# Layer norms on ScalarE, two pairs of sums on VectorE and a second stage in three parts, in a one-core transformer block

### What does this kernel compute?

```python
mod = (silu(c) @ wmod).reshape(1, 6, 1, -1)
sa, ca, ga, sb, cb, gb = (mod[:, i] for i in range(6))
ga, gb = ((2 * (g >= 0) - 1) * jnp.maximum(jnp.abs(g), 0.25) for g in (ga, gb))
h = layernorm(x) * (1 + ca) + sa                # (x - mean) / sqrt(var + 1e-5)
x = x + ga * attention(h)                       # rotary, causal softmax, 4-bit weights
h = layernorm(x) * (1 + cb) + sb
probs = softmax(h @ W_router.T)                 # 8 experts
p, idx = top_k(probs, 2); p = p / p.sum()
combine = einsum('nk,nke->ne', p, one_hot(idx, 8))
hw = einsum('nd,erd->ner', h, A) * combine[:, :, None]
x = x + gb * (h @ W_base.T + b_base + 2.0 * einsum('ner,eor->no', hw, B))
```

### What was edited?

The last step of both layer norms goes from VectorE to ScalarE: an activation with a scale (inverse deviation) and a bias (minus mean times inverse deviation). The bias takes two small new operations, a negation beside the variance and a "shift" on ScalarE. In the last group the last two pairs, not only the last, are added by VectorE alone, without ScalarE's scaling and GpSimd's adds. The second stage works in three parts of 4, 2 and 2 tiles rather than two of 4, and the product of the router's share and the expert columns stays in PSUM. Costs in the task list and all weights of the scheduler (LEAD from 1 to 16.5, the FAVOUR tables) have other values, so the order of instructions differs in all groups.

```diff
-HALVES = (0, 1)
+SOON, DIRECT = 3, PAIRS - 2
+SPAN = ((0, 4), (4, 2), (6, 2))
+def part_of(t):
+    return max(c for c, (start, _) in enumerate(SPAN) if POS[t] >= start)
+HALVES = (0, 1, 2)
...
-        work.add("dve", 0.42, "normed", t, n, [("deviation", t, n, 0)] + [("turn", 5, 5, 0)] * n)
+        work.add("act", 0.2, "shift", t, n, [("deviation", t, n, 0)])
+        work.add("act", 0.6, "normed", t, n, [("shift", t, n, 0)] + [("turn", 5, 5, 0)] * n)
...
-        free = [("lora_mix", HALVES[i - 1], 0, 0)] if i else [("max", *HEADS[-1], 0)]
+        free = [("lora_low", c - 1, 0, 0)] if i else [("max", *HEADS[-1], 0)]
...
-    for u, (h, c) in enumerate(OUTS):
-        if c:
-            del work[LAST, "sum", PAIRS - 1, u]
+    for p in range(DIRECT, PAIRS):
+        for u, (h, c) in enumerate(OUTS):
+            if c:
+                del work[LAST, "sum", p, u]
+                work[LAST, "add", p, u] = ("dve", 0.82, ...)
...
-NEAR, LATE, SETTLE = 0.45, 0.085, 37.2
-PREFERENCE, LEAD = 5.7, 1
+NEAR, LATE, SETTLE = 0.45, 0.085, 28.7
+PREFERENCE, LEAD = 5.2, 16.5
...
-    router_ps, lora_bank = ring[:, 2, :], [ring[:, 2, :], out_ps[1][:, :]]
+    router_ps, lora_bank = ring[:, 2, :], [ring[:, 2, :], ring[:, 2, :], out_ps[1][:, :]]
...
+    def shift(t, n):
+        act.wait_ge(ln_rstd, ln(t, n))
+        act.wait_ge(ln_var, 2 * ln(t, n))
+        act.activation(stats[:, t, 5:6], stats[:, t, 4:5], ACT.Copy, scale=stats[:, t, 3:4]).then_inc(ln_shift, 1)
+    def normed(t, n):
+        act.wait_ge(ln_shift, ln(t, n))
+        if n == 1:
+            act.wait_ge(pt_filled, bank_t(LAST, 5, 5))
+        act.activation(x_in[:, t, :], ln_src[n][:, place(t, n), :], ACT.Identity, bias=stats[:, t, 5:6],
+                       scale=stats[:, t, 3:4]).then_inc(ln_normed, 1)
...
-    def normed(t, n):
-        dve.tensor_scalar(x_in[:, t, :], ln_src[n][:, place(t, n), :], stats[:, t, 0:1], stats[:, t, 3:4],
-                          ALU.subtract, ALU.mult).then_inc(ln_normed, 1)
...
-    dve.scalar_tensor_tensor(mix, lora_bank[half(c) - 1], SCALING, mix, ALU.mult, ALU.mult).then_inc(lora_mixed, 1)
+    dve.scalar_tensor_tensor(scaled_, scaled_, SCALING, mix_all[:, tokens(c)], ALU.mult, ALU.mult).then_inc(lora_mixed, 1)
```

More of the change, by code:

```diff
@@ L202, in layernorm_tasks @@
     for i, t in enumerate(tiles):
[L203 to L206, removed]
-        work.add("dve", 0.42, "normed", t, n, [("deviation", t, n, 0)] + [("turn", 5, 5, 0)] * n)
+        work.add("dve", 0.68, "stats", t, n, ready(t), arrival(i))
+        work.add("dve", 0.15, "aggregate", t, n, [("stats", t, n, 0)])
+        work.add(*(("dve", 0.3) if n else ("pool", 0.45)), "variance", t, n, [("aggregate", t, n, 0)])
+        work.add("pool", 0.65, "deviation", t, n, [("variance", t, n, 0)])
+        work.add("act", 0.2, "shift", t, n, [("deviation", t, n, 0)])
+        work.add("act", 0.6, "normed", t, n, [("shift", t, n, 0)] + [("turn", 5, 5, 0)] * n)
 def second_layernorm_tasks(work):
@@ L234, in first_layernorm_tasks @@
         work.add("act", 0.67, "x_high", kt, 1, [("columns", 0, kt, 0), ("turn_x", ST - 1, 0, 0)])
-        work.add("dve", 0.7, "x_full", kt, 0, [("x_high", kt, 1, 0)])
-        work.add("dve", 0.6, "x_low_a", kt, 0, [("x_high", kt, 0, 0)])
-        work.add("pool", 1.27, "x_low_b", kt, 0, [("x_high", kt, 1, 0), ("x_full", kt, 0, 0)])
+        work.add("dve", 0.8, "x_full", kt, 0, [("x_high", kt, 1, 0)])
+        work.add("dve", 0.72, "x_low_a", kt, 0, [("x_high", kt, 0, 0)])
+        work.add("pool", 1.45, "x_low_b", kt, 0, [("x_high", kt, 1, 0), ("x_full", kt, 0, 0)])
 def low_on_pool(j):
@@ L278, in program_tasks @@
             arrival = MOD_ARRIVAL + 1.3 * c if b == 0 else 28.0 + 1.3 * c if b == 1 else 0
-            table.add("dve", 1.22, "columns", b, c, [("silu_rows" if b else "silu_copy", b > 0, 0, 0)] + [("columns", b - 1, c, 0)] * (b > 0), arrival)
-    table.add("dve", 0.6, "gate_sign", 0, 0, [("columns", 2, KT - 1, 0)])
+            table.add("dve", 1.5 if b else 1.9, "columns", b, c, [("silu_rows" if b else "silu_copy", b > 0, 0, 0)] + [("columns", b - 1, c, 0)] * (b > 0), arrival)
+    table.add("dve", 2.2, "gate_sign", 0, 0, [("columns", 2, KT - 1, 0)])
     for j in range(PROJ):
         for part in range(2):
-            table.add("dve", 0.5, "w_scaled", j, part, [("w_low", 0, 0, 0)] * (j == PROJ - 1), CODES_ARRIVAL[j])
+            table.add("dve", 0.68, "w_scaled", j, part, [("w_low", 0, 0, 0)] * (j == PROJ - 1), CODES_ARRIVAL[j])
         table.add("act", 0.54, "w_high", j, 0, [("w_scaled", j, 1, 0)])
-        table.add(*(("pool", 1.4) if low_on_pool(j) else ("dve", 0.9)), "w_low", j, 0, [("w_high", j, 0, 0)])
+        table.add(*(("pool", 1.1) if low_on_pool(j) else ("dve", 1.3)), "w_low", j, 0, [("w_high", j, 0, 0)])
     more(0, table)
@@ L350, in program_tasks @@
         p = i // 2
-        table.add("pe", 0.44, "acc_turn", t, 0, [("add", p, len(OUTS) - 2, 0), ("sum" if p < PAIRS - 1 else "add", p, len(OUTS) - 1, 0), ("low", *KEYS[ACC_TURN[p] - 1], 0)])
+        table.add("pe", 0.44, "acc_turn", t, 0, [("add", p, len(OUTS) - 2, 0), ("sum" if p < DIRECT else "add", p, len(OUTS) - 1, 0), ("low", *KEYS[ACC_TURN[p] - 1], 0)])
         table.add("dve", 0.62, "mix_add", t, 0, [("acc_turn", t, 0, 0), ("rot_sum", REP, 1, 0)]
@@ L363, in program_tasks @@
     for i, c in enumerate(HALVES):
-        h = [("h_low", t, 1, 0) for t in ORDER if POS[t] // 4 == c]
-        free = [("lora_mix", HALVES[i - 1], 0, 0)] if i else [("max", *HEADS[-1], 0)]
+        h = [("h_low", t, 1, 0) for t in ORDER if part_of(t) == c]
+        n = SPAN[c][1]
+        free = [("lora_low", c - 1, 0, 0)] if i else [("max", *HEADS[-1], 0)]
         for kt in range(KT):
-            table.add("pe", 0.66, "router", c, kt, h + free + [("low_ffn", KT - 1, 0, 0)])
-        table.add("act", 0.7, "logits_copy", c, 0, [("router", c, KT - 1, 0)])
@@ L369, in program_tasks @@
[L369 to L375, removed]
@@ L376, in program_tasks @@
-        table.add("act", 0.6, "spread_copy", c, 0, [("spread", c, 0, 0)])
+            table.add("pe", 0.172 * n, "router", c, kt, h + free + [("low_ffn", KT - 1, 0, 0)])
+        table.add("act", 0.12 + 0.12 * n, "logits_copy", c, 0, [("router", c, KT - 1, 0)])
+        table.add("pe", 0.1 * n, "logits_turn", c, 0, [("logits_copy", c, 0, 0)])
+        table.add("dve", 1.75, "top_in", c, 0, [("logits_turn", c, 0, 0)])
+        table.add("act", 0.25, "top_exp", c, 0, [("top_in", c, 0, 0)])
+        table.add("dve", 2.3, "top", c, 0, [("top_exp", c, 0, 0)] + [("mix_turn", c - 1, 0, 0)] * (i > 0))
@@ L377, in program_tasks @@
+        table.add("pe", 0.12 * n, "mix_turn", c, 0, [("top", c, 0, 0)])
+        table.add("act", 0.12 + 0.12 * n, "mix_copy", c, 0, [("mix_turn", c, 0, 0)])
+        table.add("pe", 0.26 * n, "spread", c, 0, [("mix_copy", c, 0, 0)])
+        table.add("act", 0.12 + 0.12 * n, "spread_copy", c, 0, [("spread", c, 0, 0)])
         for kt in range(KT):
-            table.add("pe", 0.66, "lora", c, kt, [("router", c, KT - 1, 0), ("acc_turn", ORDER[-1], 0, 0) if i else ("spread_copy", c, 0, 0)])
-        table.add("dve", 0.62, "lora_mix", c, 0, [("lora", c, KT - 1, 0), ("spread_copy", c, 0, 0)])
@@ L380, in program_tasks @@
-        table.add("act", 0.55, "lora_high", c, 0, [("lora_mix", c, 0, 0)])
-        table.add("dve", 0.62, "lora_low", c, 0, [("lora_high", c, 0, 0)])
+            table.add("pe", 0.172 * n, "lora", c, kt, [("router", c, KT - 1, 0), ("acc_turn", ORDER[-1], 0, 0) if c == len(SPAN) - 1 else ("spread_copy", c, 0, 0)])
+        table.add("dve", 0.14 + 0.14 * n, "lora_mix", c, 0, [("lora", c, KT - 1, 0), ("spread_copy", c, 0, 0)])
+        table.add("act", 0.12 + 0.12 * n, "lora_high", c, 0, [("lora_mix", c, 0, 0)])
@@ L382, in program_tasks @@
+        table.add("dve", 0.14 + 0.14 * n, "lora_low", c, 0, [("lora_high", c, 0, 0)])
     for i, t in enumerate(DENSE):
@@ L392, in program_tasks @@
         if i < SOON:
-            table.add("dve", 0.6, "early", t, 0, [("dense", t, KT - 1, 0), ("bias", t, 0, 0)])
+            table.add("dve", 0.69, "early", t, 0, [("dense", t, KT - 1, 0), ("bias", t, 0, 0)])
             room = [("final", DENSE[i - 1], 0, 0) if i else ("early", DENSE[SOON - 1], 0, 0)]
-        table.add("pe", 0.65, "experts", t, 0, room + [("lora_low", POS[t] // 4, 0, 0), ("b_low", 0, 0, 0)])
-        table.add("dve", 0.6, "final", t, 0, [("experts", t, 0, 0), ("bias", t, 0, 0)])
-    for u, (h, c) in enumerate(OUTS):
-        if c:
-            del work[LAST, "sum", PAIRS - 1, u]
-            names = [x for x in work[LAST, "add", PAIRS - 1, u][2] if x[1] != "sum"]
-            work[LAST, "add", PAIRS - 1, u] = ("dve", 0.78, names + [(LAST - 1, "sum", PAIRS - 1, len(OUTS) - 1)], 0.0)
+        table.add("pe", 0.65, "experts", t, 0, room + [("lora_low", part_of(t), 0, 0), ("b_low", 0, 0, 0)])
+        table.add("dve", 0.69, "final", t, 0, [("experts", t, 0, 0), ("bias", t, 0, 0)])
+    for p in range(DIRECT, PAIRS):
```

(131 more changed lines are left out.)

27 lines of the change are left out of this document (1 added, 26 removed), and 17 rows, old and new, of the table TILE_FAVOUR.

### What did one profiled run look like?

The page is one execution under the profiler, slowest core; times in us unless marked ns, Lnnn a source line. Parts: engine busy times, 40 slices in busy tenths (PEclk is TensorE's granted clock), DMA queues, the critical chain, the costliest instruction groups (busy, mean ns, idle before and its releaser), DMA issues.

```text
span 968.9 us, 17564 instructions
## 1 busy us (share of the span) xinstructions
PE 933.2 (96%) x5380; PEld 799.5 (83%) x5380; DVE 883.5 (91%) x2142; ACT 730.1 (75%) x1532; POOL 762.1 (79%) x731
## 2 busy tenths in 40 slices
PE   5898999999999999999999999999999999999797
PEld 3676888898888988898888888898889888987675
DVE  7978999999999999899999999999989999888763
ACT  3565898788987887889877887789778898778421
POOL 5574789768996899789996899689977899568730
PEclk8899999999999999999999999999999999999998
DMA  9431100101010100101010101010010001102011
GB/s 323 141 116 49 45 1 1 56 1 55 1 35 22 39 17 18 40 22 35 1 46 11 55 1 34 23 37 19 2 55 12 12 2 67 55 22 79 1 44 44
DMA packets 20877, 39.73 MB, mean 41 GB/s; under 512 B 3240, under 2 KB 6704, under 8 KB 20784
## 3 DMA queue, kind: packets, MB, share of 16 engines
q1 hardware_dynamic: 20784, 38.60, 12.4%
HBM read 36.50 MB, written 2.10 MB: 40 GB/s over the span
## 4 chain that ended last, share of the span: by engine, by line
PE 57%; POOL 17%; DVE 13%; issue 7%; ACT 4%; DMA 0%; POOLq 0%; SPq 0%; DVEq 0%; ACTq 0%
PE ring L1716 9%; PE bank L1752 8%; PE bank L1630 5%; PE bank L1631 5%; PE bank L1632 5%; PE ring L1736 4%; PE ring L1737 4%; PE ring L1738 4%; POOL acc L1028 4%; POOL q_lo L983 4%; PE bank L1775 4%; PE bank L1776 3%; POOL prob L1035 3%; DVE prob L1481 2%; POOL proj_f L990 2%
## 5 line engine op out<-in xcount | busy, mean ns | idle before, releaser
L1035 POOL TENSOR_SCALAR prob<-prob,inv_sum 128x1024 f32<-128x1024 f32 (+7 forms) x256 | 201.4, 793 | 98.9 <-DVE inv_sum L1442 95.2
L1189 ACT ACTIVATE prob<-prob,neg_max 128x1024 f32<-128x1024 f32 (+7 forms) x256 | 197.6, 774 | 61.6 <-DVE neg_max L1481 60.3
L1488 DVE TENSOR_TENSOR pt_lo<-bank,pt_hi 128x512 fp32r<-128x512 f32 x288 | 196.9, 684 | 12.6 <-ACT pt_hi L1084 11.2
L1084 ACT ACTIVATE pt_hi<-bank 128x512 fp32r<-128x512 f32 x288 | 170.1, 595 | 49.9 <-PE bank L1632 29.8
L1752 PE MATMUL bank<-ident,prob 128*128 128x128 f32 x1152 | 168.6, 273 | 4.1 <-DVE pt_lo L1488 2.8
L1752 PEld LDWEIGHTS bank<-ident,prob 128*128 128x128 f32 x1152 | 137.6, 141 | 33.8 <-DVE pt_lo L1488 7.4
L1481 DVE CUSTOM_DVE_ANT_0 prob<-ring,mask 128x512 f32<-128x512 f32 (+5 forms) x256 | 135.4, 531 | 5.8 <-PE ring L1738 5.5
L1736 PE MATMUL ring<-k_hi,q_hi 128*128 128x512 f32 (+5 forms) x384 | 137.5, 358 | 2.4 <-DVE neg_max L1481 2.4
L1716 PE MATMUL ring<-h_hi,w_hi 128*128 128x512 f32 x336 | 138.4, 412 | 0.4 <-DVE proj_f L1417 0.4
L1775 PE MATMUL bank<-ctx_hi,wo_codes 128*128 128x256 f32 x512 | 131.7, 286 | 1.1 <-DVE acc L1461 0.4
L1716 PE MATMUL ring<-h_lo,w_hi 128*128 128x512 f32 x336 | 132.3, 394 | 0.0
(11 more groups left out here) (197 smaller groups left out, 2161.0 us busy)
## 6 DMA issues: line engine op xcount, KB each, us to landing
w_int<-in_qkv_w SPq DMA_DIRECT2D x28, 384.0 KB, 3.0
w_int<-in_o_w SPq DMA_DIRECT2D x32, 256.0 KB, 2.6
acc<-in_mod_t SPq DMA_DIRECT2D x12, 512.0 KB, 5.8
prob<-in_hid SPq DMA_DIRECT2D x4, 512.0 KB, 5.0
out_x<-acc SPq DMA_DIRECT2D x8, 256.0 KB, 2.0
prob<-in_first_s SPq DMA_DIRECT2D x5, 256.0 KB, 8.9
cos_s<-in_hid SPq DMA_DIRECT2D x4, 256.0 KB, 2.8
sin_s<-in_hid SPq DMA_DIRECT2D x4, 256.0 KB, 3.8
```

Source lines behind the costliest of these rows:

```text
L1035: ins = pool.tensor_scalar(probs(t, g), probs(t, g), inv_sum[:, u:u + 1], 1.0, ALU.mult, ALU.mult)
L1084: act.activation(dst, src, ACT.Copy).then_inc(done, 1)
L1189: ins = act.activation(probs(t, h + i), probs(t, h + i), ACT.Exp, bias=neg_max[:, u:u + 1], scale=-1.0, accum_out=row_sum[:, u:u + 1])
L1488: dve.tensor_tensor(pt_lo[:, u, :], pt_ps[u][:, :], f32(pt_hi[:, u, :]), ALU.subtract).then_inc(pt_lo_done, 1)
```

### How long did it take before?

| What | Before |
|---|---|
| time, median of 3 runs | 972.59 us (963.41 to 973.09) |
| time of the profiled execution | 970.74 us |
| its span in the profile | 968.9 us |
| TensorE busy (PE) | 933.2 us, 96% |
| VectorE busy (DVE) | 883.5 us, 91% |
| ScalarE busy (ACT) | 730.1 us, 75% |
| GpSimd busy (POOL) | 762.1 us, 79% |
| chain that ended last | PE 57%, POOL 17%, DVE 13%, issue 7%, ACT 4% |

### Did it help?

The edit hardly moved the run time (+0.35%).

The kernel after takes 968.32 us (median of 20 runs, 967.62 to 971.52), the kernel before in the same batch 965.13 us (20 runs, 962.85 to 973.09): a ratio of 1.0035, 95% interval [1.0021, 1.005], so the change made it slower by about a third of a per cent. The times of the kernel before fall into two clusters, 963 to 967 us and 969 to 973 us, and two of the three runs behind the 972.59 us shown above lay in the slower one.

The account below looks back on a forecast made before the run. The prediction took TensorE to bound the middle, with gains only at the two ends where it waits. Its terms, 3 + 5 + 2 + 2.5 - 2 = 10.5 us off 972.6, gave 962 us, range 953 to 971.

Parts of the forecast that it names:

- the middle, put at zero: Middle 750 us, bound by TensorE: nothing takes work off it there, order drawn anew, so zero, give or take 5 us.
- the end, put at 7.5 us of gain: End of the run: 5 us from VectorE's hold-up, 2 from GpSimd adds, 2.5 from smaller parts, less 2 for new work.
- 5 us from VectorE's hold-up: TensorE's wait from 900 to 920 us: the operation held up on VectorE moves to ScalarE, giving back some 5 us.
- The start, 3 us: First 40 us: eight normalised tiles of 0.53 us leave VectorE's chain, about 4.2 us, counted as 3 us of gain.
- Parts of two tiles, 2.5 us: Close of the run: with a last part of two tiles, half of twelve closing matmuls come earlier, 2.5 us of gain.
- the sums, 2 us: Last group: GpSimd adds ahead of the sums' transposes go for the next to last pair, shortening their chain by perhaps 2 us.
- The strongest way to the other side: Middle: redrawn order leaves TensorE 2% more gaps, 15 us, ending near 983 us if the ends also disappoint; slower had 0.08.

### Why was the prediction wrong?

The forecast was 10.5 us faster; the kernel became about 3 us slower (968.3 against 965.1 us). The main cause is the order of instructions that the scheduler draws, from its new weights and costs, for the middle of the run, where no operation was changed: a group of heads takes 106.9 us in place of 105.7 us, and groups 1 to 6 together 641.9 in place of 635.8 us. With the old order put back there and all else left as changed, the groups again took 105.7 us and the kernel 965.0 us in place of 968.5. With the new order in the old kernel's middle they took 106.9 us. Two steps of the forecast failed: the middle, put at zero, cost 6.1 us and made the kernel slower; and the end, put at 7.5 us of gain, lost 1.3 us, since 5 of the 7.5 rested on a wait that a second traced execution of the kernel before did not have. So even the old middle gave no 10.5 us: with it the kernel was 1.2 us shorter than the kernel before (966.2 us beside it). By stretch, from one traced execution of each kernel, that of the kernel before being the second (spans 962.4 and 965.9 us):

| Stretch | Before | After | Difference | Forecast |
|---|---|---|---|---|
| to the end of group 0 | 138.1 us | 134.2 us | -3.9 us | -3 us |
| groups 1 to 6 | 635.8 us | 641.9 us | +6.1 us | 0, give or take 5 |
| group 7 and the rest | 188.5 us | 189.8 us | +1.3 us | -7.5 us |
| sum | 962.4 us | 965.9 us | +3.5 us | -10.5 us |

The 968.3 us lie inside the stated 953 to 971 us, but that is luck: the forecast starts from 972.6 us, 7.5 us above the median that 20 runs of the kernel before gave, and from that median the same sum ends at 954.6 us.

**The middle, put at zero since nothing takes work off TensorE there.** This is the step that made the kernel slower. TensorE's busy share there (635.15 of 635.80 us before, 99.9%) was read as a bound that an order cannot move. It does say that there is next to no idle time to win back, but not that an order can add none. Here are four groups of heads as one stretch, before (second execution) and after; first the length, then TensorE's busy time:

```profile
242.40:665.40 423.00, 422.55 (x2513) 368.59 (x2512) 406.64 (x982) 349.50 (x737) 366.62 (x345) 1.00 0.09 26
```

```profile
243.10:670.60 427.50, 424.38 (x2514) 368.02 (x2513) 409.81 (x981) 349.71 (x737) 364.26 (x345) 1.00 0.09 26
```

The four groups take 4.5 us more, 1.1 us each. TensorE is idle for 3.1 us of the 427.5, where it was idle for 0.45 of the 423.0. Most of that stands ahead of the projection (the product whose rows on h_hi and w_hi follow). Before, second execution:

```profile
L1716 PE MATMUL ring<-h_hi,w_hi 128*128 128x512 f32 x192 | 78.8, 410 | 0.0
...
L1630 PE MATMUL bank<-pt_hi,v_hi 128*128 128x512 f32 x144 | 60.5, 420 | 0.0
```

After:

```profile
L1749 PE MATMUL ring<-h_hi,w_hi 128*128 128x512 f32 x192 | 78.8, 410 | 1.9 <-DVE w_f L1450 1.9
...
L1663 PE MATMUL bank<-pt_hi,v_hi 128*128 128x512 f32 x144 | 63.4, 440 | 0.2
```

Once in each group the projection waits for VectorE, whose combine (it scales a part of the projection and adds it to the rest) has to free the bank of PSUM, 1.9 us of idle time in all, where it never waited before. With the new order between the old ends the same wait is there (1.8 us), with the old order between the new ends it is gone. It costs more than the idle time shows, since matmuls overlap in the profile. One of the four waits, in the kernel after (start, duration, engine, line, what, idle time):

```profile
375.55 0.28 PE L1808 MATMUL bank<-ctx_hi,wo_codes 128*128 128x256 f32 x1
375.67 0.28 PE L1809 MATMUL bank<-ctx_lo,wo_codes 128*128 128x256 f32 x1
...
376.49 0.50 PE L1749 MATMUL ring<-h_hi,w_hi 128*128 128x512 f32 x1 [0.54 <-DVE w_f L1450]
```

A matmul of 0.28 us is followed by the next after 0.12 us; here the next starts after 0.82 us, so 0.70 us are lost where the row shows 0.54 idle. From start to start the four waits lose 2.5 us of the 4.5. Another 0.7 us of idle time stand ahead of the output product; the rest, about 1.3 us, is in smaller pieces that were not settled.

The second pair of rows, the first matmul of each product with the values at 440 ns in place of 420, is no loss of its own. In both kernels this matmul takes 480 ns directly behind a block of transposes and 393 to 401 ns on average elsewhere, and 72 of the 144 stand behind one after, 44 before. Behind a block its start is recorded 0.03 us after that of the last transpose, while the transposes of a block follow each other every 0.11 us: the longer record takes in time that the transposes use.

**The end, 5 us from VectorE's hold-up.** The forecast took an operation of 5.7 us on VectorE, which kept TensorE idle near 910 us, for a part of the kernel. In a second traced execution of the same kernel it took 0.81 us and the run ended 6.5 us sooner. The idle TensorE that the forecast read from 900 to 920 us came out of that wait: it was busy for 14.53 us of the 20 in the first execution, for 18.61 in the second. Against the first execution the kernel after did gain at the end, 189.8 us in place of 194.9 from the end of group 6 on; against the second it lost 1.3 us. What the move to ScalarE is worth without the wait hangs on the order: with the layer norms put back on VectorE in the changed kernel's order, the last stretch grew by 3.7 us and the time from 968.5 to 971.9 us; moved to ScalarE in the old order, both ends grew in the traced execution and the time rose from 966.8 to 970.0 us.

**The start, 3 us.** The size was right (2.3 and 3.9 us in two traces of the changed kernel), the reason not, so that is luck. With the layer norms back on VectorE the start stays at 135.2 us; moved to ScalarE alone, in the old order, they lengthen it from 138.1 to 141.7 us in the execution traced. The gain comes with the redrawn order and the rest of the change in that stretch; what in it brings the gain was not separated.

**Parts of two tiles, 2.5 us, and the sums, 2 us.** The close of the run did get shorter: from the last score matmul to the end it takes 83.2 us against 85.2. In the last 12 us the granted clock is 0.98 and TensorE is busy for 8.49 us in the kernel after, 0.86 and 6.00 us in the kernel before. But group 7 ahead of it takes 106.6 us against 103.3, with 23 matmul records more in it, and the whole stretch is 1.3 us longer. The parts and the sums were not undone one by one, so their shares of that, and what lengthens group 7, stay open.

**The strongest way to the other side** named the right place, gaps in the middle, at 15 us and 983 us; it was 6 us, and the 0.08 for "slower" gave it too little weight. The measured third of a per cent lies within the 1% that had 0.40.

### What carries over to other kernels?

Where an order of instructions is drawn by a scheduler, a change of its weights is a change to the whole kernel: compare the period of the repeating part before anything else, and keep the order fixed outside the changed stretch when the stretch itself is to be judged. An engine that is 99.9% busy has next to no idle time to win back, but a new order can still slow it: here 1.1 us of 105.7 per group, of which the idle time showed about 0.7. Compare from start to start what follows a wait: a mean duration can grow (420 to 440 ns here) without any loss. A single operation that takes ten times its usual time is worth a second trace before it is put into a sum.

### What did the runs show of the hardware?

A VectorE operation on SBUF that takes 0.53 us in the clear took 5.72 us beside an unbroken row of GpSimd operations, and 0.81 us in another execution in which both engines came to it within 0.1 us of the same time. In the slow case it ended 0.3 us after the last of the four GpSimd operations that began while it lasted, so it seems not to have got in between two of them. The layer norm's last step takes 0.82 us on ScalarE, with scale and bias read per partition, and no execution that was traced showed it longer than 0.86 us. A 128x512 matmul of the products with the values shows 480 ns in the profile directly behind a block of 128x128 transposes and about 400 ns elsewhere, in both kernels.
